# A transformer layer with mixture of experts on eight cores: evacuations moved between engines, and two loops reordered

### Which function is being tuned?

```python
q_lat = hidden_states @ Wq_down.T + bq_down
kv_lat = hidden_states @ Wkv_down.T + bkv_down
...
scores = jnp.einsum('bhqd,bhkd->bhqk', q, k) / math.sqrt(HD)
attn = jax.nn.softmax(scores, axis=-1)
out = jnp.einsum('bhqk,bhkd->bhqd', attn, v)
...
return out @ Wo.T + bo
...
h = _rmsnorm(x, rms_weight)
logits = ht @ router_w
probs = jax.nn.softmax(logits, axis=-1)
topv, topi = jax.lax.top_k(probs, K)
...
x = x + _L0_attn_ref(_layernorm(x, axis=-1), ...)
x = x + _L0_ffn_ref(_layernorm(x, axis=-1), ...)
```

### Which lines change?

In `p1a` the loop body is cut in three functions, and the layernorm of group g+1 is issued between the transposes and the latent matmuls of group g. In `pa` the four scalings at the end of a round are done by VectorE (`tensor_scalar`) instead of ScalarE (`activation`). In `pb` a chunk is cut in a stage A (projection, residual, norm) and a stage B (`hT`, router), and stage A of chunk tc+1 is issued ahead of stage B of chunk tc; `h_tok` is doubled and lies in the buffers `ao_r`; the transposes of stage B go in four waves of four through `PS1` instead of two waves of eight through both tensors.

```diff
-        for g in range(6):
+        def emit_ln_group(g):
...
+        def emit_transposes(g):
...
+        def emit_latents(g):
...
+        emit_ln_group(0)
+        for g in range(6):
+            emit_transposes(g)
+            if g + 1 < 6:
+                emit_ln_group(g + 1)
+            emit_latents(g)
...
-                wait(TEN, self.sM, evac_abs[R - 1])
+                wait(TEN, self.vM, evac_abs[R - 1])
...
-                wait(SCA, self.vM, r4_abs[R])
                 last = None
                 for qc in range(4):
                     qcg = qt * 4 + qc
-                    last = inc(SCA, self.sM, lambda e, qc=qc, qcg=qcg, h_=h_, rb_=rb_:
-                               e.activation(self.ao[qcg][:, h_ * P:(h_ + 1) * P],
-                                            self.PS1[:, qc * 512: qc * 512 + 128],
-                                            AF.Identity, scale=rb_[:, qc:qc + 1]))
+                    last = inc(VEC, self.vM, lambda e, qc=qc, qcg=qcg, h_=h_, rb_=rb_:
+                               e.tensor_scalar(self.ao[qcg][:, h_ * P:(h_ + 1) * P],
+                                               self.PS1[:, qc * 512: qc * 512 + 128],
+                                               rb_[:, qc:qc + 1], None, ALU.mult))
                 evac_abs[R] = last
...
+        def stage_a(tc):
             if tc >= 2:
                 wait(SYN, self.vM, opev[tc - 2])
             xo_dma[tc] = dma(SYN, self.dX, self.x_ot[tc % 2][:, :],
                              d["x_own"][tc * P:(tc + 1) * P, :])
             if tc >= 2:
                 wait(SYN, self.tM, aotr[tc - 2])
+                wait(SYN, self.tM, bstage[tc - 2][3])
             ao_dma[tc] = dma(SYN, self.dX, self.ao_r[tc % 2][:, :], d["aosp"][tc])
             self.waitt(TEN, ao_dma[tc])
+            if tc >= 1:
+                wait(TEN, self.vM, opev[tc - 1])
+            if tc >= 2:
+                wait(TEN, self.sM, bstage[tc - 2][1])
+                wait(TEN, self.vM, bstage[tc - 2][2])
...
+            wait(SCA, self.tM, aotr[tc])
+            s_h_d[tc] = self.chn(SCA, self.sM, lambda e, a0=a0, tc=tc: e.activation(
+                self.h_tok2[tc % 2][:, :], self.acc[:, a0:a0 + H], AF.Identity,
                 bias=self.sc_f[:, 0:1], scale=self.sc_e[:, 0:1]))
...
+        def stage_b(tc):
+            wait(TEN, self.sM, s_h_d[tc])
...
+            for wave in range(4):
+                if wave > 0:
+                    wait(TEN, self.sM, s_ev)
+                for kk in range(3):
+                    k = wave * 4 + kk
+                    em(TEN, lambda e, k=k, kk=kk, tc=tc:
+                       e.transpose(self.PS1b[:, kk * 1024: kk * 1024 + P],
+                                   self.h_tok2[tc % 2][:, k * P:(k + 1) * P], self.ident_bf[:, :]))
...
+            bstage[tc] = (s_ev, s_pu, v_ct, t_h)
+
+        stage_a(0)
+        for tc in range(8):
+            if tc + 1 < 8:
+                stage_a(tc + 1)
+            stage_b(tc)
...
+        self.h_tok2 = self.ao_r
```

More of the change, by code:

```diff
@@ L289, in alloc_all @@
         self.sel_sb = sb("sel_sb", [8, NE * P], F32, PB, PC)
-        self.h_tok = sb("h_tok", [P, H], BF16, PB, PB)
+        self.sc_a2 = sb("sc_a2", [P, 1], F32, P0, PD)
+        self.sc_b2 = sb("sc_b2", [P, 1], F32, P0, PD)
         self.gbuf = [sb(f"gbuf{i}", [P, 2048], BF16, PC, PC) for i in range(2)]
@@ L425, in p1a @@
         tlat_last = {}
-        for g in range(6):
-            src = d["x_full"] if g < 4 else d["x_own"]
+        def emit_ln_group(g):
+            src_d = d["x_full"] if g < 4 else d["x_own"]
             row0 = (g % 4) * 512 if g < 4 else (g - 4) * 512
@@ L434, in p1a @@
                     wait(SCA, self.tM, ttr_last[g - 1])
-                dtgt = dma(SYN, self.dX, buf[:, :], src[row0 + tc * P: row0 + (tc + 1) * P, :])
+                dtgt = dma(SYN, self.dX, buf[:, :], src_d[row0 + tc * P: row0 + (tc + 1) * P, :])
                 self.waitt(VEC, dtgt)
@@ L487, in p1a @@
             ttr_last[g] = t_tr
[L488 to L492, removed]
+        def emit_latents(g):
             if g < 4:
-                Wt, bias_t, outs, col0 = self.W2, self.bkvd, self.kv_latT, g * 512
+                Wt, bias_t, outs, col0 = self.W2, self.bkvd, self.kv_latT, (g % 4) * 512
                 self.waitt(TEN, self.tok_w2)
@@ L515, in p1a @@
                 wait(SCA, self.tM, t_l)
-                latev[(g, m)] = inc(SCA, self.sM, lambda e, m=m, po=po, bias_t=bias_t, outs=outs, col0=col0:
-                                    e.activation(outs[m][:, col0:col0 + 512], self.PS0[:, po:po + 512],
-                                                 AF.Identity, bias=bias_t[:, m:m + 1]))
+                latev[(g, m)] = self.chn(SCA, self.sM, lambda e, m=m, po=po, bias_t=bias_t, outs=outs, col0=col0:
+                                         e.activation(outs[m][:, col0:col0 + 512], self.PS0[:, po:po + 512],
+                                                      AF.Identity, bias=bias_t[:, m:m + 1]))
             tlat_last[g] = t_l
+        emit_ln_group(0)
[4 more added lines that the diff above has]
+            emit_latents(g)
         self.latev_last = latev[(5, 3)]
@@ L742, in pa @@
                 wait(VEC, self.tM, pvpair[(R, 7)])
-                if R >= 1:
-                    wait(VEC, self.sM, evac_abs[R - 1])
                 sb_ = self.s4[R % 2]
@@ L751, in pa @@
                     sb_[:, 3:4], self.PS1[:, 3 * 512 + 128: 3 * 512 + 129]))
-                r4_abs[R] = inc(VEC, self.vM, lambda e, sb_=sb_, rb_=rb_: e.reciprocal(rb_[:, :], sb_[:, :]))
-                wait(SCA, self.vM, r4_abs[R])
+                r4_abs[R] = self.chn(VEC, self.vM, lambda e, sb_=sb_, rb_=rb_: e.reciprocal(rb_[:, :], sb_[:, :]))
                 last = None
@@ L769, in pa @@
         for qcg in range(8):
-            wait(SYN, self.sM, evac_abs[30 if qcg < 4 else 31])
+            wait(SYN, self.vM, evac_abs[30 if qcg < 4 else 31])
             self.ao_spill[qcg] = dma(SYN, self.dX, self.d["aosp"][qcg], self.ao[qcg][:, :])
@@ L788, in pb @@
         opev = {}
-        prev_outproj_ev = None
-        for tc in range(8):
+        aoev = {}
+        s_h_d = {}
+        bstage = {}
+        def stage_a(tc):
             if tc >= 2:
@@ L794, in pb @@
                              d["x_own"][tc * P:(tc + 1) * P, :])
-            self.waitt(SYN, self.ao_spill[tc])
             if tc >= 2:
                 wait(SYN, self.tM, aotr[tc - 2])
+                wait(SYN, self.tM, bstage[tc - 2][3])
             ao_dma[tc] = dma(SYN, self.dX, self.ao_r[tc % 2][:, :], d["aosp"][tc])
             self.waitt(TEN, ao_dma[tc])
+            if tc >= 1:
[3 more added lines that the diff above has]
+                wait(TEN, self.vM, bstage[tc - 2][2])
             for wave in range(2):
@@ L824, in pb @@
                     aotr[tc] = t_w
-            if prev_outproj_ev is not None:
-                wait(TEN, self.vM, prev_outproj_ev)
+                    aoev[tc] = v_w
             for nsl in range(4):
@@ L843, in pb @@
             a0 = tc * H
-            prev_outproj_ev = self.chn(VEC, self.vM, lambda e, tc=tc, a0=a0: e.tensor_add(
+            opev[tc] = self.chn(VEC, self.vM, lambda e, tc=tc, a0=a0: e.tensor_add(
                 self.acc[:, a0:a0 + H], self.PS0[:, :], self.x_ot[tc % 2][:, :]))
-            opev[tc] = prev_outproj_ev
             for gi in range(4):
@@ L869, in pb @@
             wait(SCA, self.vM, v_sb)
-            s_h = inc(SCA, self.sM, lambda e, a0=a0: e.activation(
-                self.h_tok[:, :], self.acc[:, a0:a0 + H], AF.Identity,
+            wait(SCA, self.tM, aotr[tc])
+            s_h_d[tc] = self.chn(SCA, self.sM, lambda e, a0=a0, tc=tc: e.activation(
+                self.h_tok2[tc % 2][:, :], self.acc[:, a0:a0 + H], AF.Identity,
                 bias=self.sc_f[:, 0:1], scale=self.sc_e[:, 0:1]))
             if tc == 0 and _TAPS:
[L874 to L890, removed]
+                self.wait(SYN, self.sM, s_h_d[tc])
@@ new lines, in stage_a @@
+                self.tap("htok0", self.h_tok2[0][:, :])
+        def stage_b(tc):
+            wait(TEN, self.sM, s_h_d[tc])
+            if tc + 1 in aoev:
+                wait(TEN, self.vM, aoev[tc + 1])
+            if tc >= 1:
+                wait(TEN, self.vM, bstage[tc - 1][2])
+                wait(TEN, self.sM, bstage[tc - 1][1])
+            s_ev = None
+            for wave in range(4):
[6 more added lines that the diff above has]
+                                   self.h_tok2[tc % 2][:, k * P:(k + 1) * P], self.ident_bf[:, :]))
+                k = wave * 4 + 3
+                t_h = inc(TEN, self.tM, lambda e, k=k, tc=tc:
@@ L891, in pb @@
                           e.transpose(self.PS1b[:, 3 * 1024: 3 * 1024 + P],
-                                      self.h_tok[:, k * P:(k + 1) * P], self.ident_bf[:, :]))
+                                      self.h_tok2[tc % 2][:, k * P:(k + 1) * P], self.ident_bf[:, :]))
                 wait(SCA, self.tM, t_h)
```

(25 more changed lines are left out.)

### What does the profiler show before the change?

The page is one execution under the profiler, slowest core; times in us unless marked ns, Lnnn a source line. Parts: engine busy times, 40 slices in busy tenths (PEclk is TensorE's granted clock), DMA queues, the critical chain, the costliest instruction groups (busy, mean ns, idle before and its releaser), DMA issues.

```text
span 3151.7 us, 29874 instructions; the slowest of 8 cores (3128.3 to 3151.7 us)
## 1 busy us (share of the span) xinstructions
PE 2344.7 (74%) x11593; PEld 1080.0 (34%) x11818; DVE 738.9 (23%) x1345; ACT 633.7 (20%) x1033; POOL 102.6 (3%) x202
## 2 busy tenths in 40 slices
PE   0354536746666745445799999999999999999996
PEld 0122212104444422222344444444444434444443
DVE  5445363130000011222112121212212121222202
ACT  1322233307777721111000000000000000000000
POOL 1000000000000000000000000000000000000000
PEclk9866768858999876667799999999999999999998
DMA  8312000000032030110733415253443416253422
GB/s 132 109 67 94 27 0 0 1 0 1 1 58 50 1 114 20 40 41 0 116 71 67 81 32 102 41 107 54 81 80 58 81 33 110 40 94 67 80 54 107
DMA packets 48314, 182.39 MB, mean 58 GB/s; under 512 B 5656, under 2 KB 9768, under 8 KB 43056
## 3 DMA queue, kind: packets, MB, share of 16 engines
q0 software_dynamic: 40224, 130.13, 24.0%
q1 hardware_dynamic: 7952, 50.33, 4.3%
HBM read 297.93 MB, written 12.58 MB: 99 GB/s over the span
## 4 chain that ended last, share of the span: by engine, by line
PE 67%; DVE 11%; ACT 10%; issue 7%; DMA 4%; POOL 1%; DVEq 0%; ACTq 0%; SPq 0%; POOLq 0%; PEldq 0%
PE PS L1059 16%; PE PS L1013 15%; PE PS L1022 14%; ACT A_T L736 5%; PE PS L830 4%; PE PS L699 3%; PE PS L508 3%; PE PS L599 2%; DMA ubuf<-up_r 2%; PE PS L727 1%; DVE stats L438 1%; ACT hT L900 1%; PE PS L722 1%; DMA x_in<-x_full 1%; ACT ao L758 1%
## 5 line engine op out<-in xcount | busy, mean ns | idle before, releaser
L1013 PE MATMUL PS<-hT,gbuf 128*128 128x512 bf16 x2257 | 522.7, 388 | 26.2 <-DMA ubuf<-up_r 17.0
L1059 PE MATMUL PS<-dbuf,a_fm 128*128 128x512 bf16 x2186 | 504.6, 387 | 37.7 <-DVE a_fm L1045 32.6
L1022 PE MATMUL PS<-hT,ubuf 128*128 128x512 bf16 x2186 | 490.2, 379 | 2.2
L1033 ACT ACTIVATE t1b<-PS 128x1024 f32<-128x1024 f32 x72 | 73.7, 1023 | 1463.2 <-PE PS L1027 1463.2
L1013 PEld LDWEIGHTS PS<-hT,gbuf 128*128 128x128 bf16 x2304 | 228.5, 100 | 315.4 <-issue 57.2
L1059 PEld LDWEIGHTS PS<-dbuf,a_fm 128*128 128x128 bf16 x2232 | 221.3, 99 | 311.3 <-issue 58.5
L1022 PEld LDWEIGHTS PS<-hT,ubuf 128*128 128x128 bf16 x2232 | 218.3, 98 | 263.4
L736 ACT ACTIVATE A_T<-PS,ebias 128x1024 bf16<-128x1024 f32 x256 | 276.6, 1118 | 71.8 <-PE PS L727 71.1
L699 PE MATMUL PS<-V,A_T 128*128 128x129 bf16 x1792 | 164.3, 239 | 130.3 <-ACT A_T L736 128.6
L1043 DVE TENSOR_TENSOR t2b<-t1b,PS 128x1024 f32<-128x1024 f32 x64 | 78.2, 1221 | 773.8 <-ACT t1b L1033 773.8
L1071 DVE TENSOR_TENSOR acc<-PS,acc 128x2048 f32<-128x2048 f32 x72 | 165.0, 2292 | 372.1 <-PE PS L1064 372.1
(11 more groups left out here) (202 smaller groups left out, 1498.5 us busy)
## 6 DMA issues: line engine op xcount, KB each, us to landing
gbuf<-gate_r POOLq DMA_DIRECT2D x64, 512.0 KB, 5.1
ubuf<-up_r POOLq DMA_DIRECT2D x64, 512.0 KB, 7.5
dbuf<-down_w POOLq DMA_DIRECT2D x8, 4096.0 KB, 27.6
x_in<-x_full SPq DMA_DIRECT2D x16, 1024.0 KB, 4.9
x_in<-x_own SPq DMA_DIRECT2D x8, 1024.0 KB, 5.0
WoT<-woT POOLq DMA_DIRECT2D x1, 8192.0 KB, 55.3
x_ot<-x_own SPq DMA_DIRECT2D x8, 1024.0 KB, 4.9
out<-acc SPq DMA_DIRECT2D x1, 8192.0 KB, 21.4
```

The source lines that it names most:

```text
L1013: e.matmul(ps_g[:, half * 512:(half + 1) * 512], gb[:, k * P:(k + 1) * P], self.hT[k][:, half * 512:(half + 1) * 512], start=(k == 0), sto ...
L1022: e.matmul(ps_g[:, 1024 + half * 512: 1024 + (half + 1) * 512], ub[:, k * P:(k + 1) * P], self.hT[k][:, half * 512:(half + 1) * 512], star ...
L1059: e.matmul(ps_d[:, nsl * 512:(nsl + 1) * 512], self.a_fm[m][:, tc * P:(tc + 1) * P], self.dbuf[:, m * H + nsl * 512: m * H + (nsl + 1) * 512],
```

### What were the times without the change?

| | |
|---|---|
| median of three runs | 3157.88 us (3157.46 to 3451.42) |
| profiled execution: time, span of the slowest core | 3153.26 us, 3151.7 us |
| busy, share of the span | TensorE 74%, VectorE 23%, ScalarE 20% |
| most of `p1a`, 90 to 350 us: TensorE busy, granted clock | 123.18 of 260.00 us, 0.71 |
| `pa`, 700 to 1133 us: TensorE busy, ScalarE busy, clock | 296.21 and 308.43 of 433.00 us, 0.89 |
| `pb`, 1133 to 1505 us: TensorE busy, clock | 176.19 of 372.00 us, 0.69 |
| `pc`, 1505 to 3130 us: TensorE busy, clock | 1537.98 of 1625.00 us, 0.97 |

### What was expected?

The prediction summed waits on the path in three stages that wait rather than work: attention 65 us, layernorm and latents 10, output projection 3, together 78 us gained. It forecast 3080 us, range 3050 to 3115 us.

### Did it help?

Change in run time: -2.5%.

The changed kernel took 3070.32 us (median of 9 runs) against 3152.36 us before (median of 10). The ratio is 0.9747, 95% interval 0.973 to 0.9765, so it is faster by some 80 us. The profiled execution took 3069.16 us, with a span of 3067.6 us. Medians and highest times include a few executions in which a die ran at a lower clock; the ratios here leave those out.

A forecast was written before the change was run, and what follows sets the result against it.

The forecast's parts named there:

- Attention: End of each attention round: scalings moved to VectorE let exponentials and products start earlier; 2.1 us for 31 rounds, 65 us.
- Layernorm ahead of the latents: Layernorm and latents: only two latent blocks overlap, as evacuations stand behind normalisations; 2 us for five groups, 10 us.
- Output projection: Output projection: the wait for the normalised chunk stays, four waves cost about what two did; 0 to 5 us gained, 3.
- The strongest way to the other side: TensorE stays slow after rounds, output projection costs 5 us for 8 chunks, attention gives 50: 3150 us; within 2%, chance 0.27.

### Why was the prediction right?

The change gained 80 us by the ratio of 0.9747 (medians 3152.36 and 3070.32 us); the forecast was 3080 us, 78 us less. The main cause is the end of the attention round. There, ScalarE's four scalings kept the next exponential waiting, TensorE with it, and behind that wait TensorE's clock fell in 26 of 31 rounds to the lower (1.2 GHz) of its two levels. With the scalings moved to VectorE and all else left as it was, attention went from 447.9 to 375.9 us; the full change brought it to 376.0 us.

**Attention: right in mechanism; the two halves were mis-sized in opposite directions.** The forecast took 2.1 us for each of 31 rounds, 65 us: some 1.7 us for products that start earlier, and the rest for the clock. Measured: 13.51 us a round before, 11.17 after, 2.34 us a round, 71.9 us for the stage on the slowest core (67.4 on the mean of eight). Runs show both halves:

- The clock. In the kernel before, five of 31 rounds took 12.41 to 12.69 us and the others 13.28 to 14.08. The timeline of the kernel before shows one round of each kind in succession and a later one (start, duration), and the windows view the first two whole (granted clock third from the end):

```profile
713.92 1.14 ACT L758 ACTIVATE ao<-PS,r 128x128 bf16<-128x128 f32 x4 [1.60 <-DVE r L752]
...
716.42 0.56 PE L699 MATMUL PS<-V,A_T 128*128 128x129 bf16 x7 [2.48 <-ACT A_T L736]
...
726.34 1.14 ACT L758 ACTIVATE ao<-PS,r 128x128 bf16<-128x128 f32 x4 [1.67 <-DVE r L752]
...
728.84 0.88 PE L699 MATMUL PS<-V,A_T 128*128 128x129 bf16 x7 [2.54 <-ACT A_T L736]
...
877.60 0.56 PE L699 MATMUL PS<-V,A_T 128*128 128x129 bf16 x7 [2.54 <-ACT A_T L736]
```

```profile
713.65:726.06 12.41, 8.11 (x80) 4.83 (x80) 0.53 (x5) 9.50 (x12) 0.00 (x0) 1.00 0.01 2
726.06:739.99 13.93, 9.59 (x81) 5.88 (x80) 0.54 (x6) 9.61 (x12) 0.00 (x0) 0.88 0.01 1
```

  After a wait of 2.48 us the seven products took 0.56 us; after the next, of 2.54 us, 0.88 us, and the exponentials behind them came late; after a later one, again of 2.54 us, 0.56 us. With extra matmuls in the wait, every round was of the short kind: 12.44 us on average, so the clock was worth 1.06 us a round (13.51 - 12.44, before rounding), 33 us in all. The forecast had put "about another us" on the clock as an if and took only some 0.4 us of it (2.1 less 1.7).
- The order. From 12.44 us with the clock held to 11.17 us with VectorE scaling is 1.27 us, 39 us in all. The forecast had said 1.5 us for the exponential and 1.7 us for the products. Counted from the start of the reciprocals that end a round, the exponential came at 0.02 us instead of 1.29 us, and the products at 1.56 us instead of 2.77 us (medians of 31 rounds), so 1.3 and 1.2 us earlier. VectorE's four scalings took 1.13 us, ScalarE's 1.14; the gain is not a faster engine. With the scalings left on ScalarE and only issued behind the next exponential the kernel already gained 24 us, clock and order together; of rounds at full clock that order alone took 0.53 us (12.41 to 11.88), and VectorE scaling beside the exponential another 0.75 us (to 11.13).

So the order gave 1.27 us where 1.7 were forecast, and the clock 1.06 us where some 0.4 were. That the sum of 2.1 came so close to 2.34 us is in part luck.

**Layernorm ahead of the latents: right in mechanism, undersized.** The forecast said that only two of four latent blocks would overlap, since the first evacuation stands behind four normalisations on ScalarE, and took 10 us. From the first transpose to the end of the last evacuation the stage took 273.3 us before and 258.0 after, 15.3 us less. The wait did move as told: TensorE's wait for the normalised rows (104.0 us for five groups, 206.7 us less the first group's 102.7 us) became 74.9 us (59.1 + 15.8) for the evacuations in the middle of the latents. What was undersized is the difference, 3 us a group instead of 2. The latent matmuls were slower after the change (450 ns against 413 on average, 10.9 us over the stage) and the transposes faster (271 against 298 ns, 4.9 us), so TensorE's own time ate part of the gain. No run had this reordering alone; with the scalings moved to VectorE alone the stretch from the first transpose to the first exponential took 600.6 us, against 599.3 us before and 586.0 us after the full change.

**Output projection: right.** The forecast was 0 to 5 us gained, 3 as the term, since ScalarE and VectorE still do the next chunk's norm before they empty the older chunk's tiles; the stage took 355.1 us against 355.3. The reload of the attention rows, which might have shown, lands 3.6 us after its issue and holds TensorE only for the first chunk, 18.1 us against 18.2 us before. That the order on ScalarE is what ate the overlap is shown: with the norm of the next chunk issued behind the older chunk's tiles the stage took 306.2 us and the kernel 3021.1 us. The Trainium skill says of ScalarE's and VectorE's queues, in "PSUM — Partial Sum Buffer", section "Engine vs sequencer instructions", that they are strictly first in, first out; this trace agrees: tiles that were ready at 1383.4 us were emptied from 1393.88 us on, behind the normalisation, though ScalarE was idle until 1389.16 us.

**The strongest way to the other side** was that TensorE stays slow behind a round and that reloads and waves in the output projection cost 5 us a chunk, 3150 us. Neither came: the clock of the attention stage rose from 0.89 to 0.99, and the chunks cost nothing more.

**What stays open.** The experts, which no edit touches, took 3.5 us longer on the slowest core. That says nothing of the change: on the eight cores the stage took 1632.7 to 1649.1 us before and 1634.0 to 1650.0 us after. With the wait filled with matmuls it was 14.2 us longer on the slowest core than before, and TensorE's waits for the two kinds of weight transfers are 14.0 us of that (28.5 and 8.7 us against 17.0 and 6.2). With the scalings moved alone it was 17.7 us longer; these waits are 5.7 us of that (20.3 and 8.6) and a wait for a product of VectorE 7.7 us. Why the transfers came later on those cores was not tried. It is open too why, after waits of the same length, the clock fell in some rounds and held in others.

### What carries over to other kernels?

Reordering a loop overlaps work only if every engine's own list lets it: look at what stands ahead of each evacuation on the engine that does it, since a wait that merely changes its name (10.89 us before, 11.79 us after) is no gain. Work that sits between two dependent steps of the busiest chain should go to an engine that is idle there, even if that engine is no faster (1.13 against 1.14 us). A short TensorE wait can cost twice, once as idle time and once by the clock behind it: read the products that follow it (0.88 against 0.56 us after waits of 2.54 us) and the granted clock, and not the wait alone.

### What was not expected?

- Waits of the same length left the clock high or not: in the kernel before it held in five of 31 rounds, in four of them behind the 2.54 us that are usual, and with waits of 2.01 us in 12 of 31 rounds. With 1.26 us it held in all.
- Sixteen useless matmuls in each round, 25 us of extra TensorE work, made the attention stage 33.5 us shorter on the slowest core (28.5 on the mean of eight).
